# Three weight buffers for the expert slots, and a slot loop that runs on through the borders between phases

### Which function is being tuned?

```python
def _moe_layer(x, rw, rb, g, b, w1, b1, w2, b2):      # 4 experts, 128 -> 512 -> 128, top 2
    logits = jnp.einsum('bsh,he->bse', x, rw) + rb
    probs = jax.nn.softmax(logits, axis=-1)
    vals, idx = jax.lax.top_k(probs, K)
    vals = vals / vals.sum(axis=-1, keepdims=True)
    xhat = normalised x
    xe = xhat[None] * g[:, None, None, :] + b[:, None, None, :]
    h = jax.nn.gelu(jnp.einsum('ebsh,ehf->ebsf', xe, w1) + b1[:, None, None, :], approximate=False)
    y = jnp.einsum('ebsf,efh->ebsh', h, w2) + b2[:, None, None, :]
    expert_out = x[None] + y
    comb = jnp.einsum('bsk,bske->bse', vals, jax.nn.one_hot(idx, E, dtype=x.dtype))
    return jnp.einsum('bse,ebsh->bsh', comb, expert_out)

for l in range(L):
    x = _moe_layer(x, router_w[l], ...)
# L0_attn_ref picks the 27 tokens of largest norm in each row as queries and attends with 16 heads
x = x + _L0_attn_ref(xn, ...) + _L0_ffn_ref(xn, ...)
```

### What was edited?

There are three buffers for the first and for the second weights of a slot instead of two. The room for them comes from the dense part: the weights of layer 0 now lie in the same tiles (four for each kind, one per expert), so the first slot loads wait for the dense part's end; the gathered results and the packing of weights get a tile of their own. With three places a slot compares its expert with that of three slots before. The slot loop no longer ends with each phase: the transposes and the hidden block of a new phase's first slots are issued in the last two slots of the phase before it. SyncE's order of issue in a slot changes with this: weights for slot g+3 first, then the rows.

```diff
+    LAST = NP * NS - 1
+    NB = 3
-        w1_hi = sb("w1_hi", [P, E, F], fp32r)
-        w1_lo = sb("w1_lo", [P, E, F], fp32r)
+        wb1 = [sb(f"wb1_{e}", [P, W1C], fp32r) for e in range(E)]
+        wb2 = [sb(f"wb2_{e}", [P, W2C]) for e in range(E)]
+        w1_hi, w1_lo = ([t[:, k * F:(k + 1) * F] for t in wb1] for k in range(2))
-        w2 = sb("w2", [P, E, FC, D])
-        wb1 = [sb(f"wb1_{i}", [P, W1C], fp32r) for i in range(2)]
-        wb2 = [sb(f"wb2_{i}", [P, W2C]) for i in range(2)]
+        w2 = [t[:, 0:FC * D].rearrange("p (c h) -> p c h", h=D) for t in wb2]
...
-        gy = w2[:].rearrange("p e c h -> p (e c h)").rearrange("p (r k h) -> p r k h", r=RING, k=2)
+        gy = sb("gy", [P, RING, 2, D])
+        staged = [gy[:, i * RING // 2:(i + 1) * RING // 2].rearrange("p r k h -> p (r k h)") for i in range(2)]
...
+        def beside(s):
+            p, k = divmod(s - 2, NS)
+            return p + 1 < NP and 0 <= k - 2 < NPAIR
...
             def load_wb1(s):
-                if s >= 2:
-                    sp.wait_ge(act_gelu, 2 * s - 2)
+                if s >= NB:
+                    sp.wait_ge(act_gelu, 2 * (s - NB) + 2)
...
             def load_wb2(s):
-                if s >= 2:
-                    sp.wait_ge(dve_ys, s - 1)
+                if s >= NB:
+                    sp.wait_ge(dve_ys, s - NB + 1)
...
+            sp.wait_ge(dve_y, NG * E + 2)
             for s in range(3):
                 fetch(s)
-            load_wb1(0)
-            load_wb2(0)
-            load_wb1(1)
-            for p in range(NP):
-                g0 = p * NS
-                load_xs(g0)
-                load_xs(g0 + 1)
-                load_wb2(g0 + 1)
-                load_xs(g0 + 2)
-                load_wb1(g0 + 2)
-                for k in range(NS):
-                    g = g0 + k
-                    if g + 3 < NP * NS:
-                        fetch(g + 3)
-                    if k > 0:
-                        store_y(g - 1)
-                        if g + 1 < NP * NS:
-                            load_wb2(g + 1)
-                    if k + 3 < NS:
-                        load_xs(g + 3)
-                    if k + 1 < NS and g + 3 < NP * NS:
-                        load_wb1(g + 3)
-                    if p == NP - 1 and k in (3, 5, 7, 9):
-                        store_out(NP, k - 3)
-                store_y(g0 + NS - 1)
+                load_wb1(s)
+                load_wb2(s)
+            for s in range(3):
+                load_xs(s)
+            for g in range(LAST + 1):
+                p, k = divmod(g, NS)
+                if g + 3 <= LAST:
+                    fetch(g + 3)
+                if g > 0:
+                    store_y(g - 1)
+                if g + 3 <= LAST:
+                    load_wb1(g + 3)
+                    load_wb2(g + 3)
+                    if k == NS - 2:
+                        load_xs(g + 2)
+                    if k != NS - 3:
+                        load_xs(g + 3)
+                if p == NP - 1 and k in (3, 5, 7, 9):
+                    store_out(NP, k - 3)
+            store_y(LAST)
...
-                own(V.tensor_tensor(tab[r % 2][:, 2:NS, 2], t_e[:, 2:NS], t_e[:, 0:NS - 2], ALU.not_equal))
+                own(V.tensor_tensor(tab[r % 2][:, NB:NS, 2], t_e[:, NB:NS], t_e[:, 0:NS - NB], ALU.not_equal))
...
             # TensorE
-            for p in range(NP):
-                g0 = p * NS
-                if p > 0:
-                    pe.wait_ge(dve_lo, g0)
-                to_tx(g0, 0)
-                to_tx(g0 + 1, 1).then_inc(pe_tx, 2)
-                slot_hidden(g0)
-                for k in range(NS):
-                    g = g0 + k
-                    b = batch_at(g, 0, 2)
-                    if b is not None:
-                        spread_results(b)
-                    if k + 1 < NS:
+            def transposes(s):
+                pe.wait_ge(dve_lo, s)
+                ins = to_tx(s, 0)
+                if beside(s):
+                    ins = rows_to_tx((s - 2) // NS + 1, (s - 2) % NS - 2)
+                ins.then_inc(pe_tx, 1)
+
+            to_tx(0, 0)
+            to_tx(1, 1).then_inc(pe_tx, 2)
+            slot_hidden(0)
+            for g in range(LAST + 1):
+                k = g % NS
+                b = batch_at(g, 0, 2)
+                if b is not None:
+                    spread_results(b)
+                if k < NS - 1 and g < LAST:
+                    slot_hidden(g + 1)
+                if k < NS - 2 and g + 2 <= LAST:
+                    transposes(g + 2)
+                if k < NS - 1:
+                    attend(g)
+                slot_outputs(g)
+
+                if k == NS - 2 and g + 2 <= LAST:
+                    transposes(g + 2)
+                if k == NS - 1:
+                    attend(g)
+                    if g < LAST:
+                        transposes(g + 2)
                         slot_hidden(g + 1)
-                    if k + 2 < NS:
-                        pe.wait_ge(dve_lo, g + 2)
-                        ins = to_tx(g + 2, 0)
-                        if p + 1 < NP and 0 <= k - 2 < NPAIR:
-                            ins = rows_to_tx(p + 1, k - 2)
-                        ins.then_inc(pe_tx, 1)
-                    attend(g)
-                    slot_outputs(g)
```

More of the change, by code:

```diff
@@ L285, in attention_and_experts_kernel @@
         st_pk = [sem(f"st_pk{i}") for i in range(2)]
-        ld_wb1 = [sem(f"ld_wb1_{i}") for i in range(2)]
-        ld_wb2 = [sem(f"ld_wb2_{i}") for i in range(2)]
+        ld_wb1 = [sem(f"ld_wb1_{i}") for i in range(NB)]
+        ld_wb2 = [sem(f"ld_wb2_{i}") for i in range(NB)]
         ld_xs = [sem(f"ld_xs{i}") for i in range(3)]
@@ L465, in _ @@
                 sp.wait_ge(dve_pack, m + 1)
-                sp.dma_start(pk1_d[m, :, 0:2 * F], wb1[m % 2][:, 0:2 * F].bitcast(fp32)).then_inc(st_pk[m % 2], 16)
+                sp.dma_start(pk1_d[m, :, 0:2 * F], staged[m % 2]).then_inc(st_pk[m % 2], 16)
             entries = {}
@@ L485, in load_wb1 @@
                 p = s // NS
-                if s >= 2:
-                    sp.wait_ge(act_gelu, 2 * s - 2)
+                if s >= NB:
+                    sp.wait_ge(act_gelu, 2 * (s - NB) + 2)
                 row, e, fresh = entries[s]
-                sp.dma_start(wb1[s % 2][:].bitcast(fp32),
+                sp.dma_start(wb1[s % NB][:].bitcast(fp32),
                              pk1_d[p // 2 * E:p // 2 * E + E][bass.ds(e, 1)].rearrange("o p f -> p (o f)"),
-                             cond=(fresh != 0)).then_inc(ld_wb1[s % 2], 16)
+                             cond=(fresh != 0)).then_inc(ld_wb1[s % NB], 16)
             def load_wb2(s):
                 p = s // NS
-                if s >= 2:
-                    sp.wait_ge(dve_ys, s - 1)
+                if s >= NB:
+                    sp.wait_ge(dve_ys, s - NB + 1)
                 row, e, fresh = entries[s]
-                sp.dma_start(wb2[s % 2][:],
+                sp.dma_start(wb2[s % NB][:],
                              pk2_d[p // 2 * E:p // 2 * E + E][bass.ds(e, 1)].rearrange("o p f -> p (o f)"),
-                             cond=(fresh != 0)).then_inc(ld_wb2[s % 2], 16)
+                             cond=(fresh != 0)).then_inc(ld_wb2[s % NB], 16)
             def load_xs(s):
@@ L569, in _ @@
                           router_b.rearrange("l e -> (l e)").partition_broadcast(P)).then_inc(ld_small, 16)
-            act.dma_start(w2[:], w2_dram[0].rearrange("e (c p) h -> p e c h", p=P)).then_inc(ld_w2, 16)
+            for e in range(E):
+                act.dma_start(w2[e], w2_dram[0, e].rearrange("(c p) h -> p c h", p=P)).then_inc(ld_w2, 16)
             for f in range(FC):
@@ L625, in gelu @@
                         ins = A.activation(hid[s % 2][:, f, 0:W], bank[(2 * s + i) % NH_PS][:, (f % 2) * W:(f % 2 + 1) * W],
-                                           ACT.Gelu, bias=wb1[s % 2][:, 2 * F + f:2 * F + f + 1].bitcast(fp32))
+                                           ACT.Gelu, bias=wb1[s % NB][:, 2 * F + f:2 * F + f + 1].bitcast(fp32))
                     ins.then_inc(act_gelu, 1)
@@ L678, in _, with keep_tx @@
                 dense_step(n)
-            for p in range(NP):
-                g0 = p * NS
[L681 to L684, removed]
-                for k in range(NS):
-                    g = g0 + k
[L687 to L690, removed]
-                    if k + 1 < NS:
-                        gelu(g + 1)
-                    if k + 2 < NS:
-                        act.wait_ge(pe_tx, g + 3)
-                        ins = keep_hi(g + 2, 0)
-                        if p + 1 < NP and 0 <= k - 2 < NPAIR:
[L697 to L700, removed]
-                    attend(g)
+            def keep_tx(s):
+                p, k = divmod(s - 2, NS)
+                act.wait_ge(pe_tx, s + 1)
+                ins = keep_hi(s, 0)
+                if beside(s):
+                    if k >= 4:
+                        act.wait_ge(pe_ys, s - 2)
```

(110 more changed lines are left out.)

### What does the profiler show before the change?

One profiled execution on the slowest core, in us unless ns is written; L12 is line 12 of the kernel. 1 busy time (PEld: TensorE's weight loads), 2 busy tenths in 40 slices (PEclk: granted clock), 3 DMA queues, 4 the chain that ended last, 5 costly groups with the idle time before them and its releaser, 6 DMA issues.

```text
span 1061.3 us, 19404 instructions
## 1 busy us (share of the span) xinstructions
PE 855.5 (81%) x6119; PEld 781.6 (74%) x6119; DVE 684.9 (65%) x2676; ACT 438.1 (41%) x1086; POOL 435.1 (41%) x464
## 2 busy tenths in 40 slices
PE   5999998879849987698878888699886998789910
PEld 2869988769739886587867887688875887678910
DVE  7837897597634666666867866478675776545312
ACT  4434553332304652544533552445542535454500
POOL 4101011610500263563646556264663726473056
PEclk8999998999869999899998998799997999989965
DMA  9993100210235243352442453324634643457322
GB/s 291 415 364 84 41 18 23 80 40 2 80 120 152 71 142 100 116 160 77 130 136 75 143 184 98 115 85 153 185 105 123 189 127 91 132 170 235 87 60 74
DMA packets 117686, 134.52 MB, mean 127 GB/s; under 512 B 14560, under 2 KB 89424, under 8 KB 117584
## 3 DMA queue, kind: packets, MB, share of 16 engines
q1 hardware_dynamic: 104056, 107.01, 31.9%
q0 software_dynamic: 12288, 25.19, 7.7%
q10 hardware_dynamic: 1240, 1.08, 0.4%
HBM read 136.49 MB, written 58.74 MB: 184 GB/s over the span
## 4 chain that ended last, share of the span: by engine, by line
PE 62%; DVE 18%; issue 7%; DMA 5%; POOL 3%; ACT 2%; SPq 1%; DVEq 0%; POOLq 0%; ACTq 0%
PE bank L1734 17%; PE bank L1609 8%; PE bank L1719 5%; PE bank L1721 4%; PE bank L1720 4%; PE bank L1786 3%; PE bank L1700 2%; DMA xs<-xs_d 2%; PE bank L1598 2%; DMA w<-ys_d,idx 2%; PE bank L1599 2%; PE bank L1600 2%; DVE rem L935 2%; POOL xs_d L791 1%; PE bank L1615 1%
## 5 line engine op out<-in xcount | busy, mean ns | idle before, releaser
L625 ACT ACTIVATE hid<-bank,wb 128x256 f32<-128x256 f32 x456 | 180.5, 474 | 286.3 <-PE bank L1721 286.2
L783 POOL DMA_INDIRECT w<-ys_d,idx x192 | 185.3, 965 | 166.0 <-DMA ys_d<-ysb 110.3
L1734 PE MATMUL bank<-wb,hid 128*128 128x128 f32 x1824 | 232.7, 282 | 7.2 <-issue 7.2
L1734 PEld LDWEIGHTS bank<-wb,hid 128*128 128x128 f32 x1824 | 223.3, 198 | 18.1 <-issue 17.0
L791 POOL DMA_INDIRECT xs_d<-xh,idx x192 | 189.6, 987 | 111.2 <-issue 52.0
L1719 PE MATMUL bank<-xT_hi,wb 128*128 128x256 f32 x456 | 146.0, 320 | 42.7 <-issue 41.3
L1721 PE MATMUL bank<-xT_lo,wb 128*128 128x256 f32 x456 | 136.4, 299 | 0.0
L1720 PE MATMUL bank<-xT_hi,wb 128*128 128x256 f32 x456 | 136.3, 299 | 0.0
L607 ACT ACTIVATE hid<-bank,bias 128x512 f32<-128x512 f32 x128 | 85.0, 688 | 117.9 <-PE bank L1600 117.8
L1236 DVE TENSOR_TENSOR xT_lo<-bank,xT_hi 128x256 fp32r<-128x256 f32 x114 | 47.3, 419 | 132.5 <-ACT xT_hi L632 115.2
L1719 PEld LDWEIGHTS bank<-xT_hi,wb 128*128 128x128 f32 x456 | 94.3, 207 | 49.2 <-issue 47.7
(11 more groups left out here) (275 smaller groups left out, 1431.5 us busy)
## 6 DMA issues: line engine op xcount, KB each, us to landing
wb<-pk_d SPq DMA_DIRECT2D x114, 514.0 KB
wb<-pk_d SPq DMA_DIRECT2D x114, 320.0 KB
xs<-xs_d SPq DMA_DIRECT2D x114, 128.0 KB
ys_d<-ysb SPq DMA_DIRECT2D x114, 128.0 KB, 1.9
xs_d<-xs SPq DMA_DIRECT2D x2, 4608.0 KB, 27.4
ys_d<-xs SPq DMA_DIRECT2D x2, 4608.0 KB, 34.8
pk_d<-wb SPq DMA_DIRECT2D x12, 512.0 KB, 3.2
raw<-in_L_ffn_w SPq DMA_DIRECT2D x4, 1024.0 KB, 7.7
```

The source lines that it names most:

```text
L625: ins = A.activation(hid[s % 2][:, f, 0:W], bank[(2 * s + i) % NH_PS][:, (f % 2) * W:(f % 2 + 1) * W], ACT.Gelu, bias=wb1[s % 2][:, 2 * F ...
L783: G.indirect_dma_start(out=gy[:, t % RING, k], out_offset=None, in_=ys_d[r % 2][:, :], in_offset=bass.IndirectOffsetOnAxis(ap=idx[r % 2][: ...
L1734: ins = T.matmul(ys_ps[:, t * D:(t + 1) * D], hid[s % 2][:, f, t * P:(t + 1) * P], wb2[s % 2][:, f * D:(f + 1) * D], start=(f == 0), stop= ...
```

### What were the times without the change?

| | |
|---|---|
| time before, median of 3 runs | 1065.19 us (1063.03 to 1066.31) |
| the profiled execution | 1063.03 us, span 1061.3 us, mean granted TensorE clock 0.913 |
| busy TensorE matmul / weight load | 855.5 us (81%) / 781.6 us (74%) |
| busy VectorE / ScalarE / GpSimd | 684.9 (65%) / 438.1 (41%) / 435.1 us (41%) |
| the chain that ended last | PE 62%, DVE 18%, issue 7%, DMA 5%, POOL 3%, ACT 2% |
| DMA | 134.52 MB, mean 127 GB/s |

### Faster or slower?

Slower: a run takes 24.6% more time than it did.

The changed kernel takes 1325.71 us (median of 4 runs, 1320.18 to 1332.1) against 1064.43 us before: a ratio of 1.2455, 95% interval 1.2378 to 1.2533. It is slower by 261 us.

A forecast was written before the change was run, and what follows sets the result against it. The prediction took TensorE to bound the kernel in the slots from 306 to 1010 us. Its terms, 1065 - 30 - 34 + 4 + 126, gave 1131 us, lowered to 1125 for overlap of stalls with old waits; range 1045 to 1185.

The forecast's parts named there:

- the mechanism of the loss: SyncE's queue: rows of slot g+3 now stand behind the copy of slot g's outputs; stalls of 126 us in all.
- the two gains: About 30 us saved at five borders, and some 34 us of waits for late weights inside the phases mostly gone.
- 1.2 us of stall on 105 slots, 126 us: Slots: later-requested rows stall TensorE, taken as 1.2 us on 105 slots after part is absorbed, 126 us.
- nearly 2 us of stall in a quiet slot: Undisturbed slots: copy to transposes takes 3.49 us, hidden block and transposes leave 1.64 us, so nearly 2 us of stall.
- absorbed by slots that wait for VectorE anyway: Slots already waiting for VectorE absorb part of the rows' stall; 1.2 us a slot was taken.
- the reloads that go ahead of the rows: SyncE's queue: the stall is more than nearly 2 us where fresh weights go ahead; no separate size given.
- 34 us for late weights: First hidden matmul: 41.3 us of waits read as late weights; some 34 inside the phases mostly go with three places.
- four terms: Whole kernel: borders -30 us, late weights -34, start +4, stalls for rows +126, added to 1065 us.
- the last for the start: Kernel start: the first six weight loads must wait for the dense part, costing about 4 us.
- The 30 us for the borders: Five phase borders: outputs 12.35 us apart become an uninterrupted slot of some 6 us, saving about 6 us each, 30.

The follow-up runs named there:

- The other orders: Changed kernel with rows requested between first and second weights: 1088.52 us; ahead of both but after the copy: 1194.28 us; kernel before with rows late: 1187.86 us.

### Why was the prediction wrong?

The prediction said slower, 1125 us, in a range of 1045 to 1185 us; measured were 1325.71 us. The direction and the mechanism of the loss were right, its size was not, and one of the two gains set against it was not there.

**Main cause of the outcome.** In SyncE's order the request for the rows of slot g+3 had moved behind the wait for the copy of slot g's outputs, and behind both weights' loads. TensorE wants those rows one hidden block after the outputs, so it waited 292.5 us for rows in place of 35.6 us. With the request moved ahead of the weights, and everything else of the change kept, the kernel took 1057.09 us and that wait was 33.6 us. Moving the request late in the kernel before, and nothing else, raised it from 1064.47 to 1187.86 us. Rows behind both weights or ahead of them, the changed kernel's two orders lie 269 us apart. With the rows ahead of the weights but still behind the copy it took 1194.28 us, so the wait for the copy accounts for 137 us and the place behind the weights for 131 us more.

**The step that failed: 1.2 us of stall on 105 slots, 126 us.** The prediction read nearly 2 us of stall in a quiet slot, took part of it off as absorbed by slots that wait for VectorE anyway, and kept 1.2 us. Leaving out the first wait of the slots, which is the start's, 277.9 us in 105 waits were measured, 2.65 us each. The quiet slot was read well: outputs went from 3.43 to 5.42 us apart, and the median wait in slots without a reload was 1.87 us. Two things were wrong beside it. The prediction named the reloads that go ahead of the rows without giving them a price or a count: 66 slots of 114 have one, and the median wait there was 2.80 us. With only 18 pairs loaded the changed kernel took 1249.1 us, 77 us less. And it took off too much: some 70 us for absorption (1.85 less 1.2 us on 105 slots) and 34 us for late weights beside it, where TensorE's waits other than for rows shrank by 81 us in all, the two together. The prediction's four terms add up to 66 us (126 - 30 - 34 + 4, the last for the start); TensorE's waits grew by 176 us (257 for rows, less 81).

**A term that was missing: TensorE's clock.** The rest of the loss is busy time. The same 6119 matmuls kept TensorE busy 936.5 us in place of 855.5. The windows view gives busy time and granted clock (the last figure but two) of the second phase of the kernel after, from its first outputs to its last:

```profile
479.00:634.00 155.00, 110.07 (x722) 100.34 (x723) 83.21 (x323) 54.58 (x143) 68.00 (x68) 0.87 0.37 108
```

The same phase of the kernel before:

```profile
434.00:546.00 112.00, 95.68 (x726) 89.74 (x725) 82.99 (x324) 55.59 (x148) 62.82 (x62) 0.95 0.41 122
```

With nearly the same number of matmuls TensorE was busy 71% of the phase instead of 85%, and the clock was 0.87 instead of 0.95, that is, more of the stretch at 1.2 instead of 2.4 GHz. Around the first border of the kernel after, a wait for rows stands ahead of a slow block of outputs:

```profile
464.53 0.66 PE L1711 MATMUL bank<-ident,xs 128*128 128x128 f32 x2 [4.96 <-DMA xs<-xs_d]
...
466.27 3.60 PE L1745 MATMUL bank<-wb,hid 128*128 128x128 f32 x16
```

A block of 16 output matmuls takes 1.95 us in the quiet stretch of that kernel. Of its 114 such blocks 33 took over 3 us, against 4 in the kernel before and 8 with the request ahead of the weights, where TensorE was busy 856.2 us again at a clock of 0.915. The Trainium skill, page "TensorE: Matmul & The Clock Gate", section "HAM oscillation — how this bites in real kernels", tells of a kernel whose waits for DMA between blocks of matmuls bring the clock down again and again; this trace agrees in part, with 105 waits and a mean clock of 0.870 against 0.913. The waits are not all of it: the changed kernel with rows ahead of the weights but after the copy waited 210.5 us for rows in 107 waits and kept 0.913, with 14 slow blocks and 879.8 us busy. What makes the difference between these two was not separated by a run.

**The 34 us for late weights were not there.** The prediction read 41.3 us of "issue" ahead of the hidden block as weights that had not arrived, and counted on a third place for weights to remove the 34 us that lie inside the phases. The timeline of the kernel before shows what ends the longest of them (L1236 is VectorE's low part of the transpose, L1719 the first hidden matmul):

```profile
483.30 0.42 DVE L1151 TENSOR_REDUCE r_pref<-r_scan 128x32 f32<-128x256 f32 x1
483.93 0.42 DVE L1236 TENSOR_TENSOR xT_lo<-bank,xT_hi 128x256 fp32r<-128x256 f32 x1 [0.21 <-DVE r_pref L1151]
...
484.46 0.55 PE L1719 MATMUL bank<-xT_hi,wb 128*128 128x256 f32 x1 [3.77 <-issue]
```

The matmul starts 0.11 us after the low part ends, and here the low part came late because VectorE was still ranking tokens. In five of the 16 waits of over 0.7 us inside the phases it started 0.03 us after ScalarE's high part, so there ScalarE was late. All 28 waits of the row, the whole 41.3 us, end 0.10 or 0.11 us after a low part. In each of them the low part, not the weights, came last, so a third place could not help; with the rows ahead of the weights and three places the wait was 45.9 us. In the kernel after it fell to 2.2 us; my reading, not tested by itself, is that the stall for rows comes first and gives VectorE and ScalarE the time. The other orders fit it: with 68.6 us of waiting for rows 33.9 us of this wait were left, with 210.5 us 10.3 us, and with 196.7 us, in the kernel before with the rows late, 12.9 us.

**The 30 us for the borders were there, and were taken back.** The prediction said that a loop running on through the borders saves about 6 us at each of five. From the last outputs of a phase to the first of the next it is, in us:

| border | 1 | 2 | 3 | 4 | 5 | sum |
|---|---|---|---|---|---|---|
| kernel before | 12.35 | 14.10 | 16.59 | 15.92 | 13.29 | 72.2 |
| changed, rows ahead of the weights | 7.80 | 5.78 | 9.11 | 10.84 | 8.97 | 42.5 |
| changed kernel as it is | 13.15 | 10.77 | 14.32 | 16.15 | 13.70 | 68.1 |

With the rows ahead of the weights 29.8 us are gained there, as forecast (30.3 us if the slots on either side are counted in, 136.2 to 105.9); in the changed kernel as it is, where a slot stalls in any case, 4.2 us. But even with the rows ahead the whole of the change gains only 7.3 us (ratio 0.9926, 0.9901 to 0.9951), because the six phases between the borders, from first outputs to last, grew from 618.1 to 641.7 us, 23.6 us. In the phases TensorE's waits for rows grew by 16 us, 8.7 us of them for the first rows of a new phase, whose transposes now fall there, and its waits at the hidden block by 11 us. One of the latter is 4.02 us for VectorE's low part (at 444.41 us), where the kernel before waits 2.65. How much of this is VectorE, which has the same work to do beside shorter borders, and how much the 20 more reloads was not separated by a run.

### What carries over to other kernels?

When loads of several kinds are issued in program order by one engine, every wait stands in front of all that comes behind it: put a new wait behind the loads whose result is wanted soonest, and write down for each load the event after which it is now requested and the one by which it is wanted. If that distance falls under the time the load takes, the loop closes through it, as here from 3.43 to 5.42 us a turn, and then the loads that stand ahead of it cost too, even a skipped one. Terms of a sum that live on the same idle time (here absorbed stalls, late weights, borders) are not to be added as if each had its own. And before a wait named "issue" is given a price as a late load, look at what ended just before it on every engine.

### What did the runs show of the hardware?

A conditional load that is skipped still takes time in SyncE's order: 0.08 us shown, and some 0.34 us on the loop of a quiet slot (5.42 us with the rows' request behind a skipped load, 5.08 us with it ahead, both after the copy of the outputs). From the issue of a rows' load of 128 KB to the transposes it was 2.23 us (1236.39 to 1238.62) where the weights ahead of it were skipped and 3.19 us (1174.38 to 1177.57) behind a reload of 514 KB and one of 320 KB, issued 4.3 and 0.5 us earlier. The medians over all slots of the changed kernel are 2.28 and 3.00 us. The Trainium skill, page "DMA: Bandwidth & Descriptors", section "Anatomy of one DMA — SWDGE (gpsimd) path", says that the DMA engines do not wait on semaphores and that any such wait happens on the issuing sequencer before dispatch. This case agrees: the same rows' load, by its place before or behind one wait of SyncE, made 1057.1 or 1194.3 us.
